# Combine logits of the last layer's slots made by transposing a copy of the slot logits, in place of a second multiplication

## Chip, cores and metric

The kernel runs on all 8 cores of one Trainium2 chip. Each core computes 4 of the 32 sequences from the patches to the output, with the same instructions and without talking to the others, so the cores differ only in their data and in how their clocks fall. The metric is the device time of the slowest core, in microseconds (us). Each core has TensorE (PE, matrix multiplication), VectorE (DVE), ScalarE (ACT), GpSimd (POOL) and SyncE (SP), which run on their own and wait for each other through semaphores.

## What is computed

The program is a transformer tower of four layers. The change lies in the last piece of the last layer, a soft mixture of experts: 37 tokens per sequence, 8 experts with 128 slots each, width 256.

```python
# _L3_ffn_ref
xn = rmsnorm(x, norm_gamma)
sn = rmsnorm(slot_embeds, slot_norm_gamma)
logits = jnp.einsum('bnd,esd->bnes', xn, sn)
dispatch = jax.nn.softmax(logits, axis=1)
b, n, e, s = logits.shape
combine = jax.nn.softmax(logits.reshape(b, n, e * s), axis=-1)
slots = jnp.einsum('bnd,bnes->besd', xn, dispatch)
h = jnp.einsum('besd,edh->besh', slots, w1) + b1[None, :, None, :]
h = jax.nn.gelu(h, approximate=False)
eo = jnp.einsum('besh,ehd->besd', h, w2) + b2[None, :, None, :]
eo = eo.reshape(b, e * s, DIM)
out = jnp.einsum('bmd,bnm->bnd', eo, combine)
```

One array of logits serves two softmaxes: `dispatch` runs over the tokens of a sequence, `combine` over all 1024 slots of a token.

## The kernel before

A core has 148 columns of tokens: 4 sequences of 37, or 2 tiles of 74 (`ROWS`), a tile being two sequences. `m.ps` is the accumulator memory, 8 banks of 512 words in each of 128 partitions. `m.wide(bank, n)` is a view of n blocks of 148 columns, two blocks to a bank, from that bank on.

The last layer is `layer3_ffn`. It calls `slot_weights`, which makes both softmaxes and brings them into the shapes that the experts need, and then `soft_experts`, which runs the 8 experts. All of it stands in one block: each engine has a list of instructions in the order in which the code was written, and only semaphores tie the lists together. No scheduler moves anything. An engine stops at the first wait that isn't met, and all that is written behind it waits too.

`slot_weights` goes like this:

- The tokens are normalised (`Normalise`) and transposed to `m.xT`, features on partitions. Eleven multiplications of a constant tile (L132) keep PE at work while the other engines do this.
- L2105: PE multiplies the slots with the tokens, 2 multiplications for each of 8 experts, so the logits stand with **slots on partitions** and 148 tokens per expert in banks 0 to 3. Every instruction of this kind shows as two records of PE in the trace. Semaphore `D_["scored"]` rises after experts 0 to 3 and again after 4 to 7.
- L2112: PE multiplies the same two arrays the other way round, so the logits stand with **tokens on partitions**: for each tile two halves of 512 slots, in banks 4 to 7, 8 instructions in all. `C_["scored"]` rises after each tile.
- DVE, for each half of the experts: maximum over tokens (L2188) and its subtraction (L2190), both read from banks 0 to 3, result in `disp`. Then for each tile the maximum over all slots (L2194), read from banks 4 to 7. Then sums (L2203, L2199) and copies of turned weights (L2097).
- ACT: exponential of each half of `disp` (L2149), the first two splits of `disp` in a rounded part and a rest (L2154), the exponential of each tile's combine logits with its sum (L2158), then the other six splits, and between them copies of turned weights (L2097, L2165, L2181).
- POOL makes the rest of each split (L2223).
- PE then turns the dispatch weights of each expert (L2121, `turn_dispatch`, 4 transposes each), which waits for POOL's rest, and the combine weights of each tile (L2129, `turn_combine`, 8 transposes each), which waits for ACT's exponential. The order is dispatch 0, 1, combine 0, dispatch 2, 3, 4, 5, combine 1, dispatch 6, 7, then the sums (L2140).

A transpose is one record of PE.

`soft_experts` begins with L2285 (`raise_pair`): the tokens times each expert's first weights. PE reaches it when its own list above is done. From there on PE is dense until the end of the kernel. `backT` is a buffer of `soft_experts` that nobody writes before its first expert is done.

Of the kernel before, what the change touches and what calls it, by code (L numbers as in the profile page):

```python
# [10 lines left out]
ACT = mybir.ActivationFunctionType  # L11
# [4 lines left out]
T = 37  # L16
NSEQ = 4
SEQ = 2
ROWS = SEQ * T
TILES = NSEQ // SEQ  # L20
COLS = ROWS * TILES
PAD_ROWS = 80
D = 256
KD = D // 128
E = 8
F = 1024
KF = F // 128
# [135 lines left out]
def tile_cols(t):  # L163
    return slice(t * ROWS, (t + 1) * ROWS)
# [1890 lines left out]
SL = 128  # L2055
# [3 lines left out]
STACK = PARTS * T  # L2059


def slot_weights(nc, m, slotsT, combT, csumT, to_slots, mean_scale, out_scale):

# [1 line left out]
    HALF = E // 2  # L2067
    with m.scope() as ctx:
        norm = Normalise(nc, m, ctx, "l3f_ln", scale=m.w["l3f_gamma"], group="l3f", rooted=True)
        disp = m.sbuf(ctx, "l3d_disp", [128, E, NSEQ, T])  # L2070
        parts = m.sbuf(ctx, "l3d_parts", [128, E, NSEQ, PARTS, T], F32R)
        d_mx = m.sbuf(ctx, "l3d_mx", [128, E, NSEQ])
        comb = m.sbuf(ctx, "l3c_comb", [ROWS, TILES, E, SL])
        c_mx = m.sbuf(ctx, "l3c_mx", [ROWS, TILES])
        csum = m.sbuf(ctx, "l3c_csum", [ROWS, TILES, E])
        D_ = {n: m.sem("l3d_" + n) for n in ("scored", "max_found", "shifted", "expd", "summed", "inverted", "high", "low",
                                             "turned")}
        kept = [m.sem("l3d_kept_scalar"), m.sem("l3d_kept_vector")]
        C_ = {n: m.sem("l3c_" + n) for n in ("scored", "max_found", "expd", "inverted", "csummed", "turned", "kept",
                                             "c_turned", "c_kept")}  # L2080
        m.slots_ready = (kept, D_["inverted"], C_["kept"], C_["c_kept"])

        def slot_logits(half):
            return m.wide(2 * half, HALF).rearrange("p e (s t) -> p e s t", t=T)

        def own(x, half):
            return x[:, HALF * half:HALF * (half + 1), :]

        def over_tokens(x):
            e, s = x.shape[1:]
            return x.rearrange("p e (s o) -> p e s o", o=1).broadcast_to([128, e, s, T])
# [5 lines left out]
        with m.block() as block:  # L2099
            @block.tensor  # L2100
            def _(pe):
                norm.tensor(pe)
                for e in range(E):
                    for k in range(KD):
                        mm = nc.tensor.matmul(m.wide(0, 8)[:, e, :], slotsT[:, k, e * SL:(e + 1) * SL], m.xT[:, k, :],  # L2105
                                              start=(k == 0), stop=(k == KD - 1))
                    if e % HALF == HALF - 1:
                        mm.then_inc(D_["scored"], 1)
                for t in range(TILES):
                    for j in range(2):  # L2110
                        for k in range(KD):
                            mm = nc.tensor.matmul(m.ps[:ROWS, 4 + 2 * t + j, :], m.xT[:, k, tile_cols(t)],  # L2112
                                                  slotsT[:, k, j * 512:(j + 1) * 512], start=(k == 0), stop=(k == KD - 1))
                    mm.then_inc(C_["scored"], 1)

                def turn_dispatch(e):
                    pe.wait_ge(D_["low"], e + 1)
                    if e >= 4:
                        pe.wait_ge(kept[e % 2], (e - 4) // 2 + 1)
                    for s in range(NSEQ):  # L2120
                        mm = nc.tensor.transpose(m.ps[:STACK, e % 4, s * SL:(s + 1) * SL],  # L2121
                                                 parts[:, e, s, :, :].rearrange("p c t -> p (c t)").bitcast(F32), m.ident[:, :])
                    mm.then_inc(D_["turned"], 1)

                def turn_combine(t):
                    pe.wait_ge(C_["expd"], t + 1)
                    for j in range(2):
                        for e in range(HALF):
                            mm = nc.tensor.transpose(m.ps[:, 4 + 2 * t + j, e * ROWS:(e + 1) * ROWS],  # L2129
                                                     comb[:, t, HALF * j + e, :], m.ident[:ROWS, :ROWS])  # L2130
                        mm.then_inc(C_["turned"], 1)

                for e in range(E):
                    turn_dispatch(e)
                    if e % HALF == 1:
                        turn_combine(e // HALF)
                pe.wait_ge(C_["csummed"], TILES)
                pe.wait_ge(C_["kept"], 3)
                for t in range(TILES):
                    mm = nc.tensor.transpose(m.ps[:E, 6, tile_cols(t)], csum[:, t, :], m.ident[:ROWS, :ROWS])  # L2140
                mm.then_inc(C_["c_turned"], 1)

            @block.scalar
            def _(act):
                norm.scalar(act)
                for half in range(2):
                    act.wait_ge(D_["shifted"], half + 1)
                    x = own(disp[:, :, :, :].rearrange("p e s t -> p e (s t)"), half)
                    nc.scalar.activation(x, x, ACT.Exp).then_inc(D_["expd"], 1)  # L2149

                def split_high(e):
                    act.wait_ge(D_["expd"], e // HALF + 1)
                    high = disp[:, e, :, :].rearrange("p s (o t) -> p s o t", o=1).broadcast_to([128, NSEQ, 2, T])
                    nc.scalar.activation(parts[:, e, :, 0:2, :], high, ACT.Copy).then_inc(D_["high"], 1)  # L2154

                def exp_combine(t):
                    act.wait_ge(C_["max_found"], t + 1)
                    nc.scalar.activation(comb[:, t, :, :].rearrange("p e s -> p (e s)"),  # L2158
                                         m.ps[:ROWS, 4 + 2 * t:6 + 2 * t, :].rearrange("p b s -> p (b s)"), ACT.Exp,
                                         bias=c_mx[:, t:t + 1], accum_out=out_scale[:, t:t + 1]).then_inc(C_["expd"], 1)  # L2160

                def keep_combine(t):
                    for j in range(2):
                        act.wait_ge(C_["turned"], 2 * t + j + 1)
                        nc.scalar.activation(combT[:, HALF * j:HALF * (j + 1), tile_cols(t)],  # L2165
                                             m.ps[:, 4 + 2 * t + j, :HALF * ROWS].rearrange("p (e n) -> p e n", e=HALF),
                                             ACT.Copy).then_inc(C_["kept"], 1)

                split_high(0)
                split_high(1)  # L2170
                exp_combine(0)
                exp_combine(1)
                for e in range(2, E):
                    split_high(e)
                    if e % 2 == 0:
                        keep(act, nc.scalar.copy, e - 2)
                    if e % HALF == 3:
                        keep_combine(e // HALF)
                keep(act, nc.scalar.copy, E - 2)
                act.wait_ge(C_["c_turned"], 1)  # L2180
                nc.scalar.activation(csumT[:, :], m.ps[:E, 6, :COLS], ACT.Copy).then_inc(C_["c_kept"], 1)  # L2181

            @block.vector
            def _(dve):
                norm.vector(dve)
                for half in range(2):
                    dve.wait_ge(D_["scored"], half + 1)
                    nc.vector.tensor_reduce(own(d_mx, half), slot_logits(half), AX.X, ALU.max).then_inc(D_["max_found"], 1)  # L2188
                    dve.wait_ge(D_["max_found"], half + 1)
                    nc.vector.tensor_tensor(disp[:, HALF * half:HALF * (half + 1), :, :], slot_logits(half),  # L2190
                                            over_tokens(own(d_mx, half)), ALU.subtract).then_inc(D_["shifted"], 1)
# [31 lines left out]
                    nc.gpsimd.tensor_tensor(parts[:, e, :, 2, :], disp[:, e, :, :], parts[:, e, :, 0, :],  # L2223
                                            ALU.subtract).then_inc(D_["low"], 1)

def soft_experts(nc, m, to_slots, combT, csumT, mean_scale, out_scale):

# [5 lines left out]
    HALF = F // 2  # L2235
    KH = KF // 2
    PER_EXPERT = 2 * NSEQ
    with m.scope() as ctx:
# [2 lines left out]
        ident = m.sbuf(ctx, "l3f_ident", [128, 128], F32R)  # L2241
        ident_rounded = m.sem("l3f_ident_rounded")
        hid = m.sbuf(ctx, "l3f_hid", [128, 2, F])
        backT = m.sbuf(ctx, "l3f_backT", [128, 2, KF, COLS])
        back = TurnBack(nc, m, ctx, "l3f", 7, 6)
        S = {n: m.sem("l3f_" + n) for n in ("upT_made", "high", "low", "turned", "raised", "gelued", "drawn", "back_kept",
                                            "lowered")}
# [198 lines left out]
def layer3_ffn(nc, m, slotsT):  # L2446
    with m.scope() as ctx:
        combT = m.sbuf(ctx, "l3f_combT", [128, E, COLS])
        csumT = m.sbuf(ctx, "l3f_csumT", [E, COLS])
        to_slots = m.sbuf(ctx, "l3f_to_slots", [STACK, E, NSEQ, SL], F32R)  # L2450
        mean_scale = m.sbuf(ctx, "l3f_mean_scale", [128, E, NSEQ])
        out_scale = m.sbuf(ctx, "l3f_out_scale", [ROWS, TILES])
        slot_weights(nc, m, slotsT, combT, csumT, to_slots, mean_scale, out_scale)
        soft_experts(nc, m, to_slots, combT, csumT, mean_scale, out_scale)


def store(nc, m, out):
# [186 lines left out]
```

## Time and profile before

| | us |
|---|---|
| median of 3 runs | 483.73 |
| lowest and highest | 483.56, 484.07 |
| the profiled execution's own time | 484.86 |
| span of its slowest core (core 6) | 483.1 |
| spans of the 8 cores | 477.3 to 483.1 |

The time of an execution is a little longer than the span of its slowest core: 484.86 against 483.1, so 1.8 us lie outside of the span. Times in the views count from the start of a core's span. "PEclk" or "granted clock" is the share of TensorE's full clock that was granted; 1.00 is 2.4 GHz and 0.50 is 1.2 GHz. Busy time of PE is modelled at its ends, so where instructions follow each other densely, the distance from start to start is the better price.

### The profile page before, as it was taken

The numbers are of one execution on the slowest core, as the hardware profiler recorded it, in microseconds if no ns is written. First come the engines' busy times: TensorE is split into PE (matmuls) and PEld (weight loads), VectorE is DVE, ScalarE is ACT, GpSimd is POOL, SyncE is SP. The second block draws the span as 40 slices with busy tenths as digits, with TensorE's granted clock in tenths as the row PEclk, the third lists the DMA queues.
The fourth block names the chain that finished last, engine by engine and source line by source line (L and its number), as shares of the span: only waits on it lengthen the run. The fifth ranks groups of instructions, "written<-read, shape, count | busy, mean of one in ns | idle before, by whom it ended". The sixth has DMA issues, their size and how long they took to land. (4 is left out here: it accounts for less than half of the span.)

```text
span 483.1 us, 8570 instructions; the slowest of 8 cores (477.3 to 483.1 us)
## 1 busy us (share of the span) xinstructions
PE 444.3 (92%) x3374; PEld 401.2 (83%) x3374; DVE 209.8 (43%) x524; ACT 188.4 (39%) x429; POOL 48.4 (10%) x52
## 2 busy tenths in 40 slices
PE   7897989988989999999888879799999999999995
PEld 5655858975868889999877866789999999999995
DVE  1393553546454466324149654544333333233321
ACT  3103031126244243435153202685554645545440
POOL 1081000100040031000005310200000000000000
PEclk8999999899799899999999999799999999999999
DMA  7991098065000005867850000000040413400000
GB/s 215 304 330 46 17 304 294 1 192 184 0 1 1 1 1 180 282 236 245 256 197 1 1 0 1 0 1 1 1 175 1 175 39 138 171 5 1 2 1 13
DMA packets 7231, 48.53 MB, mean 100 GB/s; under 512 B 852, under 2 KB 1384, under 8 KB 1800
## 3 DMA queue, kind: packets, MB, share of 16 engines
q1 hardware_dynamic: 6996, 47.75, 29.6%
q8 instruction: 27, 0.44, 0.4%
q10 hardware_dynamic: 196, 0.24, 0.2%
q14 instruction: 12, 0.10, 0.1%
HBM read 47.83 MB, written 0.15 MB: 99 GB/s over the span
## 5 line engine op out<-in xcount | busy, mean ns | idle before, releaser
L2393 ACT ACTIVATE l3f_hid<-ps,l3f_mean_scale 128x512 f32<-128x512 f32 x64 | 44.3, 692 | 54.2 <-PE ps L2309 54.2
L2319 PE MATMUL ps<-l3f_combT,l3f_hid 128*128 128x37 f32 x512 | 61.4, 278 | 0.0
L2319 PEld LDWEIGHTS ps<-l3f_combT,l3f_hid 128*128 128x128 f32 x512 | 59.8, 192 | 0.0
L132 PE MATMUL ps<-warm 128*128 128x128 f32 x368 | 51.6, 291 | 5.7 <-PEq L93 3.2
L132 PEld LDWEIGHTS ps<-warm 128*128 128x128 f32 x368 | 47.9, 204 | 8.2 <-issue 5.6
L2419 DVE SCALAR_TENSOR_TENSOR l3f_upT<-ps,pack_l3f,l3f_upT 128x148 fp32r<-128x148 f32 x64 | 20.8, 367 | 64.3 <-ACT l3f_upT L2384 64.3
L2285 PE MATMUL ps<-xT,ring 128*128 128x148 f32 x256 | 39.7, 300 | 0.8 <-DVE l3f_upT L2419 0.8
L2329 PE MATMUL ps<-l3f_backT,ring 128*128 128x148 f32 x256 | 38.5, 295 | 0.7 <-DVE l3f_backT L2428 0.7
L2297 PEld LDWEIGHTS ps<-l3f_ident,l3f_upT 128*111 128x111 f32 x256 | 34.9, 177 | 4.4 <-DVE l3f_upT L2419 0.6
L1607 PE MATMUL ps<-xT,ring 128*128 128x148 f32 x256 | 35.4, 299 | 0.9 <-ACT l2m_share L1680 0.9
L2384 ACT ACTIVATE l3f_upT<-ps,pack_l3f 128x296 fp32r<-128x296 f32 x64 | 29.3, 513 | 16.7 <-PE ps L2285 16.7
L2285 PEld LDWEIGHTS ps<-xT,ring 128*128 128x128 f32 x256 | 34.6, 194 | 1.0 <-DVE l3f_upT L2419 1.0
L1607 PEld LDWEIGHTS ps<-xT,ring 128*128 128x128 f32 x256 | 34.3, 198 | 1.1 <-ACT l2m_share L1680 1.1
L2329 PEld LDWEIGHTS ps<-l3f_backT,ring 128*128 128x128 f32 x256 | 33.9, 190 | 0.8 <-issue 0.7
L2297 PE MATMUL ps<-l3f_ident,l3f_upT 128*111 128x128 f32 x256 | 33.3, 252 | 0.5 <-DVE l3f_upT L2419 0.5
L1648 PE MATMUL ps<-l2m_hid,ring 128*128 128x148 f32 x256 | 33.5, 289 | 0.0
L1648 PEld LDWEIGHTS ps<-l2m_hid,ring 128*128 128x128 f32 x256 | 32.6, 190 | 0.2 <-issue 0.2
L1709 DVE TENSOR_TENSOR l2m_hid<-l2m_act_out,l2m_share 128x148 f32<-128x148 f32 x56 | 19.8, 362 | 29.5 <-ACT l2m_act_out L1686 29.2
L2309 PE MATMUL ps<-l3f_up,l3f_to_slots 111*128 111x512 f32 x64 | 31.3, 489 | 0.0
L2370 DVE CAST l3f_up<-ps 111x512 fp32r<-111x512 f32 x32 | 22.0, 686 | 18.2 <-PE ps L2297 18.1
L1686 ACT ACTIVATE l2m_act_out<-ps,pack_l2f 128x148 f32<-128x148 f32 x56 | 20.8, 384 | 16.0 <-PE ps L1607 7.3
L2428 DVE COPY l3f_backT<-ps 128x296 f32<-128x296 f32 x32 | 15.0, 467 | 23.3 <-PE ps L2319 23.3
(443 smaller groups left out, 642.0 us busy)
## 6 DMA issues: line engine op xcount, KB each, us to landing
ring<-in_experts_dram SPq DMA_DIRECT2D x36, 1024.0 KB, 8.8
pack_l2a<-in_pack_l2a_dram SPq DMA_DIRECT2D x1, 1684.0 KB, 21.3
pack_l<-in_pack_l_dram SPq DMA_DIRECT2D x1, 1662.0 KB, 16.4
pack_l3a<-in_pack_l3a_dram SPq DMA_DIRECT2D x1, 1299.0 KB, 11.9
pack_l2f<-in_pack_l2f_dram SPq DMA_DIRECT2D x1, 1072.0 KB, 23.0
pack_l3f<-in_pack_l3f_dram SPq DMA_DIRECT2D x1, 1058.0 KB, 14.1
pack_l0a<-in_pack_l0a_dram SPq DMA_DIRECT2D x1, 1025.0 KB, 10.9
ring<-in_tok_w_dram SPq DMA_DIRECT2D x2, 384.0 KB, 7.3
```

The source lines that it names most:

```text
L132: self.nc.tensor.matmul(self.ps[:, bank, :128], self.warm[:, :], self.warm[:, :], start=True, stop=True)
L1607: mm = self.nc.tensor.matmul(self.raised_in(c), self.w1(e)[:, k, f * 128:(f + 1) * 128], self.m.xT[:, k, :], start=(k == 0), stop=(k == KD ...
L1648: mm = nc.tensor.matmul(back.sums[:, d, :], self.w2(e)[:, f, d * 128:(d + 1) * 128], hid[:, e % 2, f, :], start=False, stop=(e == E - 1 an ...
L1686: nc.scalar.activation(act_out[:, c % 4, :], self.raised_in(c), ACT.Gelu_apprx_tanh, bias=b1[:, e, f:f + 1]).then_inc(S["gelued"], 1)
L2285: mm = nc.tensor.matmul(raised_token(e, f), w1(e)[:, k, f * 128:(f + 1) * 128], m.xT[:, k, :], start=(k == 0), stop=(k == KD - 1))
L2297: mm = nc.tensor.matmul(m.ps[:STACK, 2 + half, q * 128:(q + 1) * 128], upT[:, e % 2, half * KH + q, s, :, :].rearrange("p c t -> p (c t)") ...
L2309: nc.tensor.matmul(m.ps[:, half, :], to_slots[:STACK, e, s, :], up[:, n % 2, half * HALF:(half + 1) * HALF], start=True, stop=True).then_i ...
L2319: mm = nc.tensor.matmul(m.ps[:, 6, f * T:(f + 1) * T], hid[:, n % 2, f * 128:(f + 1) * 128], combT[:, e, s * T:(s + 1) * T], start=True, s ...
L2329: mm = nc.tensor.matmul(back.sums[:, d, :], w2(e)[:, f, d * 128:(d + 1) * 128], backT[:, e % 2, f, :], start=False, stop=(e == E - 1 and f ...
L2370: copy(up[:, n % 2, half * HALF:(half + 1) * HALF], m.ps[:STACK, 2 + half, :]).then_inc(up_kept[half], 1)
L2384: nc.scalar.activation(upT[:, e % 2, f, :, 0:PARTS:2, :], src, ACT.Identity, bias=b1[:, e, f:f + 1]).then_inc(S["high"], 1)
L2393: nc.scalar.activation(hid[:, n % 2, half * HALF:(half + 1) * HALF], m.ps[:, half, :], ACT.Gelu, scale=mean_scale[:, e, s:s + 1]).then_inc ...
```

## The change

The second multiplication goes. ACT copies the slot logits from banks 0 to 3 to on-chip memory, two experts at a time, into half of `backT` (called `raw`). PE transposes this copy, 128 slots by 74 tokens at a time, into banks 4 to 7, where the combine logits stood before in the same layout. DVE's maximum and subtraction of the dispatch softmax read the copy too, and wait for it. `backT` is made one level further out, so that both functions can use it. Semaphore `D_["scored"]` now rises after each pair of experts, and `C_["copied"]` after each copy.

```diff
+        raw = backT[:, 0, :, :]
...
         def slot_logits(half):
-            return m.wide(2 * half, HALF).rearrange("p e (s t) -> p e s t", t=T)
+            return own(raw, half).rearrange("p e (s t) -> p e s t", t=T)
...
-                    if e % HALF == HALF - 1:
+                    if e % 2 == 1:
                         mm.then_inc(D_["scored"], 1)
-                for t in range(TILES):
-                    for j in range(2):
-                        for k in range(KD):
-                            mm = nc.tensor.matmul(m.ps[:ROWS, 4 + 2 * t + j, :], m.xT[:, k, tile_cols(t)],
-                                                  slotsT[:, k, j * 512:(j + 1) * 512], start=(k == 0), stop=(k == KD - 1))
-                    mm.then_inc(C_["scored"], 1)
+                for pair in range(E // 2):
+                    pe.wait_ge(C_["copied"], pair + 1)
+                    for t in range(TILES):
+                        for e in (2 * pair, 2 * pair + 1):
+                            mm = nc.tensor.transpose(m.ps[:ROWS, 4 + 2 * t + e // HALF, e % HALF * SL:(e % HALF + 1) * SL],
+                                                     raw[:, e, tile_cols(t)], m.ident[:, :])
+                        if pair == E // 2 - 1:
+                            mm.then_inc(C_["scored"], 1)
...
                 norm.scalar(act)
+                for pair in range(E // 2):
+                    act.wait_ge(D_["scored"], pair + 1)
+                    nc.scalar.activation(raw[:, 2 * pair:2 * pair + 2, :], m.wide(pair, 2), ACT.Copy).then_inc(C_["copied"], 1)
                 for half in range(2):
                     act.wait_ge(D_["shifted"], half + 1)
...
                 norm.vector(dve)
                 for half in range(2):
-                    dve.wait_ge(D_["scored"], half + 1)
+                    dve.wait_ge(C_["copied"], 2 * (half + 1))
                     nc.vector.tensor_reduce(own(d_mx, half), slot_logits(half), AX.X, ALU.max).then_inc(D_["max_found"], 1)
...
-        backT = m.sbuf(ctx, "l3f_backT", [128, 2, KF, COLS])
...
+        backT = m.sbuf(ctx, "l3f_backT", [128, 2, KF, COLS])
+        slot_weights(nc, m, slotsT, combT, csumT, to_slots, mean_scale, out_scale, backT)
+        soft_experts(nc, m, to_slots, combT, csumT, mean_scale, out_scale, backT)
```

PE's list in `slot_weights`, before (`xn` are the normalised tokens, `l3f_slotsT` the slots, `l3d_parts` the split dispatch weights, `l3c_comb` the combine weights):

```order
L377 MATMUL ps<-ident,xn 128x74 x4
L2105 MATMUL ps<-xT,l3f_slotsT 128x148 x16
L2112 MATMUL ps<-l3f_slotsT,xT 74x512 x8
L2121 MATMUL ps<-ident,l3d_parts 111x128 x8
L2129 MATMUL ps<-ident,l3c_comb 128x74 x8
```

and after the change:

```order
L377 MATMUL ps<-ident,xn 128x74 x4
L2106 MATMUL ps<-xT,l3f_slotsT 128x148 x16
L2114 MATMUL ps<-ident,l3f_backT 74x128 x16
L2124 MATMUL ps<-ident,l3d_parts 111x128 x8
L2132 MATMUL ps<-ident,l3c_comb 128x74 x8
```

Eight instructions of 512 columns gave way to sixteen transposes of 128 columns; what stands before and behind them is the same.

ACT's list from the normalised tokens on, before:

```order
L390 ACTIVATE xT<-ps,pack_l3f 128x148
L2149 ACTIVATE l3d_disp<-l3d_disp 128x592 x2
L2154 ACTIVATE l3d_parts<-l3d_disp 128x4x74 x2
L2158 ACTIVATE l3c_comb,l3f_out_scale<-ps,l3c_mx 74x1024 x2
L2154 ACTIVATE l3d_parts<-l3d_disp 128x4x74
```

and after:

```order
L390 ACTIVATE xT<-ps,pack_l3f 128x148
L2151 ACTIVATE l3f_backT<-ps 128x296 x4
L2155 ACTIVATE l3d_disp<-l3d_disp 128x592 x2
L2160 ACTIVATE l3d_parts<-l3d_disp 128x4x74 x2
L2164 ACTIVATE l3c_comb,l3f_out_scale<-ps,l3c_mx 74x1024 x2
L2160 ACTIVATE l3d_parts<-l3d_disp 128x4x74
```

Four copies stand ahead of the first exponential; no table load came in. DVE's list keeps its order, with the two maxima and subtractions reading `l3f_backT` in place of `ps`.

## Rows read from the trace of the kernel before

**Rows 1.** View of the cores: span of each and mean granted clock.
```profile
core 3: 477.3 us, clock 0.980
core 6: 483.1 us, clock 0.972
```
**Rows 2.** Chain that ended last, in order of time, core 6: start, length, what.
```profile
289.68 4.29 PE ps L2105 x32
293.98 6.88 PE ps L2112 x16
300.88 1.23 DVE l3c_mx L2194
302.13 1.20 ACT l3c_comb L2158 x2
...
306.05 2.05 PE ps L2121 x8
308.10 0.99 PE ps L2129 x8
...
311.10 2.79 PE ps L2285 x16
```
**Rows 3.** Timeline, core 6: start, length, engine, instruction, count, idle time before it.
```profile
292.00 0.78 DVE L2188 TENSOR_REDUCE l3d_mx<-ps 128x16 f32<-128x592 f32 x1 [2.37 <-PE ps L2105]
...
294.01 0.78 DVE L2188 TENSOR_REDUCE l3d_mx<-ps 128x16 f32<-128x592 f32 x1 [0.43 <-PE ps L2105]
...
294.82 0.78 DVE L2190 TENSOR_TENSOR l3d_disp<-ps,l3d_mx 128x592 f32<-128x592 f32 x1
...
295.63 0.70 ACT L2149 ACTIVATE l3d_disp<-l3d_disp 128x592 f32<-128x592 f32 x1 [1.32 <-DVE l3d_disp L2190]
...
296.23 0.78 ACT L2154 ACTIVATE l3d_parts<-l3d_disp 128x296 fp32r<-128x296 f32 x2
...
300.68 1.04 PE L2121 MATMUL ps<-ident,l3d_parts 128*111 128x128 f32 x8
...
304.28 1.56 PE L2121 MATMUL ps<-ident,l3d_parts 128*111 128x128 f32 x8 [2.05 <-POOL l3d_parts L2223]
```
**Rows 4.** Groups by tile and line, core 6: the nearest rows to what is new.
```profile
L693 ACT ACTIVATE l3f_sumsT<-ps x1: 417/417/417, 477.9 to 477.9; 128x296 f32<-128x296 f32 x1
L702 PE MATMUL ps<-ident,l3f_sumsT x4: 273/273/306, 478.4 to 478.7; 128*74 128x128 f32 x4
L2203 DVE TENSOR_REDUCE l3f_mean_scale<-l3d_disp x2: 755/757/759, 302.6 to 306.5; 128x16 f32<-128x592 f32 x2
```
**Rows 5.** Stretches of core 6: length, busy of PE, PEld, DVE, ACT, POOL, clock, DMA.
```profile
304.00:306.00 2.00, 1.43 (x8) 0.97 (x8) 0.62 (x2) 2.00 (x7) 1.17 (x3) 0.90 0.00 0
306.00:308.00 2.00, 1.95 (x9) 1.95 (x10) 1.25 (x2) 1.33 (x4) 0.91 (x2) 0.50 0.00 0
...
312.00:314.00 2.00, 1.88 (x13) 1.66 (x12) 0.01 (x1) 0.99 (x3) 0.00 (x0) 0.89 0.00 0
```
**Rows 6.** Stretches of core 3, same columns.
```profile
300.00:302.00 2.00, 1.86 (x9) 1.40 (x10) 0.36 (x2) 2.00 (x7) 0.94 (x2) 0.76 0.00 0
...
304.00:306.00 2.00, 1.90 (x18) 1.70 (x17) 2.00 (x5) 1.41 (x3) 0.46 (x1) 0.89 0.00 0
```
**Rows 7.** Timeline of PE: turning and first group of L2285 on core 3, L2285 on core 6.
```profile
299.98 3.81 PE L2121 MATMUL ps<-ident,l3d_parts 128*111 128x128 f32 x16 [2.05 <-POOL l3d_parts L2223]
...
305.83 2.23 PE L2285 MATMUL ps<-xT,ring 128*128 128x148 f32 x16
...
310.89 2.99 PE L2285 MATMUL ps<-xT,ring 128*128 128x148 f32 x16
...
314.70 2.28 PE L2285 MATMUL ps<-xT,ring 128*128 128x148 f32 x16 [0.82 <-DVE l3f_upT L2419]
```
**Rows 8.** Records of L2285 on cores 3 and 6: count, ns min/median/max, starts.
```profile
L2285 PE MATMUL ps<-xT,ring x256: 289/289/393, 305.8 to 441.1; 128*128 128x148 f32 x128
...
L2285 PE MATMUL ps<-xT,ring x256: 289/289/542, 310.9 to 447.0; 128*128 128x148 f32 x128
```

More of the change, by code:

```diff
@@ L2059, with slot_weights @@
 STACK = PARTS * T
-def slot_weights(nc, m, slotsT, combT, csumT, to_slots, mean_scale, out_scale):
+def slot_weights(nc, m, slotsT, combT, csumT, to_slots, mean_scale, out_scale, backT):
     HALF = E // 2
@@ L2078, in slot_weights @@
         kept = [m.sem("l3d_kept_scalar"), m.sem("l3d_kept_vector")]
-        C_ = {n: m.sem("l3c_" + n) for n in ("scored", "max_found", "expd", "inverted", "csummed", "turned", "kept",
+        C_ = {n: m.sem("l3c_" + n) for n in ("copied", "scored", "max_found", "expd", "inverted", "csummed", "turned", "kept",
                                              "c_turned", "c_kept")}
@@ L2224, in _, with soft_experts @@
                                             ALU.subtract).then_inc(D_["low"], 1)
-def soft_experts(nc, m, to_slots, combT, csumT, mean_scale, out_scale):
+def soft_experts(nc, m, to_slots, combT, csumT, mean_scale, out_scale, backT):
     FIRST = 10
@@ L2452, in layer3_ffn @@
         out_scale = m.sbuf(ctx, "l3f_out_scale", [ROWS, TILES])
-        slot_weights(nc, m, slotsT, combT, csumT, to_slots, mean_scale, out_scale)
-        soft_experts(nc, m, to_slots, combT, csumT, mean_scale, out_scale)
+        backT = m.sbuf(ctx, "l3f_backT", [128, 2, KF, COLS])
+        slot_weights(nc, m, slotsT, combT, csumT, to_slots, mean_scale, out_scale, backT)
+        soft_experts(nc, m, to_slots, combT, csumT, mean_scale, out_scale, backT)
 def store(nc, m, out):
```

## The prediction

> **What bounds the kernel now.** I read the spans of the cores first [rows 1]: all eight run the same list, core 6 ends last at 483.1 us, core 3 first at 477.3. Then the chain of work that ended last, in order of time [rows 2]. The reader should see that the second multiplication, L2112, stands in it with all its length: 6.88 us, straight behind L2105, and that DVE's second maximum (300.88) starts the moment PE is done. Third the timeline of the same stretch [rows 3]: DVE has finished the dispatch softmax at 295.6 and stands idle until L2112 gives it a tile. So in this stretch PE is the bound, then a short chain DVE, ACT, POOL, then PE again, which from 306.05 on turns weights until the experts start (L2285). The experts follow densely to the end of the kernel, and the DMA share is 0.00 in the stretches around [rows 5], so no load is what the experts wait for at their start. What is saved ahead of L2285 is therefore saved at the end, on every core alike.
>
> **The change, step by step, on core 6.**
>
> 1. Removed: 8 multiplications, 6.88 us of PE [rows 2].
>
> 2. Added on PE: 16 transposes, each 74 columns of weights and 128 moving. The same form is L702, whose four start 0.1 us apart and take 0.273 each [rows 4]; the transposes of L2121 at full clock take 1.04 us for 8 [rows 3], so with 0.272 for one, (1.04 - 0.27)/7 = 0.11 from start to start. I take 0.12: 16 x 0.12 = 1.9 us. On PE alone the swap is thus worth 6.9 - 1.9 = 5.0 us. That it isn't the gain shows from what is late next.
>
> 3. Added on ACT: 4 copies of 128x296 out of the accumulator memory. The row of just this form is L693, 0.417 us [rows 4]. Three of them run while PE is still at L2105, whose pairs of experts are done 1.0 us apart (two halves of two pairs reach DVE at 292.00 and 294.01, [rows 3]). Only the last stands on the path: PE ends L2105 at 293.98, the copy runs from about 294.01 to 294.43.
>
> 4. Added waits. DVE's maximum of each half now waits for a copy in place of PE: 0.42 + 0.03 us later, first half at 292.45, second at 294.46. Everything on DVE is queued behind it. ACT's first exponential is queued behind the fourth copy (294.45 in place of 293.6), which nobody waits for then. PE's last four transposes wait for the fourth copy, which is there at 294.43 while the first twelve run until 295.3, so that wait costs nothing; the cover for it is 0.8 us. Reading from on-chip memory in place of the accumulators: L2203 reads as much from there in 0.757 us against 0.78 [rows 3, 4], so I change nothing.
>
> 5. What is late next is DVE. Second maximum 294.46 to 295.24, subtraction to 296.05 (0.78 each plus 0.03 between, [rows 3]). The transposes end at 293.8 + 15 x 0.12 + 0.27 = 295.9, ahead of that. Then L2194 for both tiles back to back, 1.22 each plus 0.03 [rows 2]: 296.08 to 297.30 and 297.33 to 298.55. Before, the second ended at 302.11.
>
> 6. ACT: exponential of the second half at 296.07 (0.70), two splits (0.78 together) until 297.45, combine exponential of tile 0 until 298.65 (1.20, [rows 2]), so the second begins at 298.65, a little after DVE's 298.57. Before it began at 302.13. The chain behind it, split 2, POOL's rest, turning from expert 2 on, is the same instructions in the same order: it starts **3.5 us** earlier.
>
> 7. PE in between. Dispatch 0 and 1 can be turned from 297.7 on, combine 0 from 298.65, both before split 2 reaches PE at about 300.8, even at half clock. There 8 dispatch transposes take 2.05 us as the view shows them, 0.23 from start to start, and 8 combine transposes 0.99 [rows 2, 5]: 1.8 + 1.0 = 2.8 us from 297.7, done at 300.5. Cover 0.3 us.
>
> 8. The clock. A mean of 0.90 over 304 to 306 is 0.4 us at 0.50, so on core 6 the clock fell at 305.6, some 1.3 us into the turning that had followed 2.05 us of idle PE [rows 3, 5]. After the change PE works less ahead of that point: from 295.9 to 300.8 it has 1.6 us of work. I expect the fall before 300.8. Then the turning of experts 2 and 3 is at half clock too, 8 x 0.23 = 1.84 us. Before, at full clock and waiting for POOL within, the same 8 held PE from 304.28 to the next start at 306.05, 1.77 us [rows 2, 3], so 0.1 us of it shows. From expert 4 on core 6 was at half clock before. Cost **0.1 us**, up to 0.3 on a core that fell later.
>
> Sum: 3.5 - 0.1 = 3.4 us. The profiled execution's 484.86 becomes 481.5; it lay 1.1 above the median of the runs. From the median: 483.73 - 3.4 = **480.3 us**. A copy that is 0.1 us longer loses 0.1; if DVE reads a little faster from on-chip memory, as L2203 does, 0.1 is won. Bounds of steps 1 to 7 together: 3.0 (the transposes priced like multiplications, two records each, which ends them at 297.8 and lets the second L2194 wait 0.5) to 3.7.
>
> The uncertain term is the clock. It came back at 304.5 on core 3, while PE was still turning [rows 6], and the first group of L2285 took 2.23 us; on core 6 it came back at 312.4, in L2285, which took 2.99 [rows 5, 7]. From the end of L2105 (PE's last one ends 0.17 us behind the first start of L2112) core 3 reached L2285 in 16.2 us and core 6 in 16.9 [rows 2, 7]. So a late return costs 0.75 + 0.75 = 1.5 us. Four cores (0, 1, 2, 6) show records of L2285 of 542 ns, half clock, and four none above 393 [rows 8]. I assume that the slowest core has it before and after.
>
> **Rivals.**
>
> A. The clock comes back late everywhere. The mechanism: PE has no multiplication, only transposes and idle time, from 293.98 until L2285 at about 307.5, 13.5 us in place of 10.0. If transposes don't lift the clock, it stays at 0.50 through the whole first group of L2285: twice 2.23 less, for the ends, a little, 4.4 us in place of 2.99, and some of the second group, 0.2. That gives 483.73 - 3.4 + 1.6 = 481.9 us. For it: four cores had the late return, in L2285. Against it: on core 3 the clock rose at 304.5 with nothing but transposes since 299.98 [rows 6, 7], 1.3 us ahead of its first L2285, and the three other cores without a slow L2285 [rows 8] were up by then too. The Trainium skill, "TensorE: Matmul & The Clock Gate", Part 4 (PE-mode transpose), says that the full clock doesn't engage for transposes, since they don't count as busy in the same way. By that rule all eight cores would be in this case; core 3's return speaks against it. I give it 16%.
>
> B. The clock falls so early that it is back earlier too. PE is dense from 300.8 on, and if the low stretch has begun by 298 it may end before L2285 on the slow core as on core 3: 1.5 us more gain, 478.8 us. 13%.
>
> C. The whole 5.0 us of PE arrive. DVE would have to take 1.6 us less for its two maxima and one subtraction; no row points to it. 478.7, 3%.
>
> D. Slower. The one mechanism is A carried on: the clock stays at half through the first expert's multiplications, because PE there waits for DVE between groups (0.82 us of idle before the second, [rows 7]). At half clock each us of work costs one more. The first group adds 1.4, the second, 2.28 us, adds 2.0, and what follows it about 2 more: 5.4 in all, 483.7 - 3.4 + 5.4 = 485.7 us. It decides once the work done at half clock behind the present return adds more than 3.4 us. Against it: on core 6, where the return was late, the second group ran at full clock (2.28 us as against 2.23 for as many). 4%.
>
> E. Nothing arrives, because the chain behind was held by something that the view doesn't show, such as the weights of the first expert. The ring's items for this layer were loaded long before, at a DMA share of 0.00 here [rows 5]. 483.7 us, 4%.
>
> **How the numbers follow.** The forecast, 480.3 with 479.6 to 481.1 as its own range, has 60%. A 16, B 13, C 3, D 4, E 4. The range for 8 in 10 takes in the forecast and the nearer part of B and A, some 80 in all: 478.8 to 482.1. Within 0.2% (1 us, about what a measurement of this kernel can tell from no change) is E and the edge of A: 5%. Slower 4%, faster 91%.
>
> **What would show it.** In the profile after: L2112's place is taken by 16 transposes in under 2 us that end at about 2 us behind L2106 (step 2); four copies of 0.42 us, the last right behind L2106 (3); the two L2200 rows on DVE back to back with no idle between (5), where before 2.2 us lay between them; the second combine exponential 4.7 us after L2106 ends, before 8.15 (6); PE idle ahead of expert 2's turning, 0.3 us at half clock and 1.5 at full (7); the granted clock at 0.50 before that turning starts (8); the first L2290 some 13.5 us after L2106's end on a core with late return and 12.8 on the others, before 16.9 and 16.2. It would be wrong if the clock is still low at the second group of L2290, if the copies take 0.8 us or more, or if L2290 waits for its weights.

## The result and the profile after

The changed kernel takes 478.74 us (median of 4 runs, 477.77 to 479.78), the kernel before 483.71 (4 runs, 483.56 to 484.07). The ratio is 0.9895, 95% interval 0.9879 to 0.9911: 5.0 us faster, and just outside the range of the prediction. Two more timings gave 0.9882 (0.9849 to 0.9915) and 0.9910 (0.9879 to 0.9941). In some executions of every kernel a group of cores had a granted clock under 0.95 and took some per cent longer, and such cores, and for the times such executions, are left out everywhere. The profiled execution took 479.11 us, the span of its slowest core, now core 4, is 477.3.

The chain that ended last, core 4, in order of time (start, length, what), answers to [rows 2]:

```profile
289.12 4.31 PE ps L2106 x32
...
293.45 0.43 ACT l3f_backT L2151
...
293.90 0.78 DVE l3d_mx L2194
...
294.70 0.79 DVE l3d_disp L2196
...
295.51 0.70 ACT l3d_disp L2155
296.21 0.68 ACT l3d_parts L2160 x2
296.89 2.18 ACT l3c_comb L2164 x4
299.07 0.35 ACT l3d_parts L2160
...
299.49 0.48 POOL l3d_parts L2229
...
300.01 3.96 PE ps L2124 x16
303.97 0.99 PE ps L2132 x8
```

PE's 6.88 us behind the slots' multiplication are gone from the chain. In their place stand the last copy, DVE's maximum and subtraction, and then ACT, which works from 295.51 to 299.4 without a pause. The timeline of core 4 shows what lies beside it, as [rows 3] did:

```profile
293.25 1.91 PE L2114 MATMUL ps<-ident,l3f_backT 128*74 128x128 f32 x16
293.45 0.42 ACT L2151 ACTIVATE l3f_backT<-ps 128x296 f32<-128x296 f32 x1 [0.59 <-PE ps L2106]
...
295.40 2.34 DVE L2200 TENSOR_REDUCE l3c_mx<-ps 74x1 f32<-74x1024 f32 x2
...
296.80 1.09 ACT L2164 ACTIVATE l3c_comb<-ps,l3c_mx 74x1024 f32<-74x1024 f32 x1
297.15 0.93 PEld L2124 LDWEIGHTS ps<-ident,l3d_parts 128*111 128x111 f32 x8 [2.25 <-POOL l3d_parts L2229]
...
297.88 1.09 ACT L2164 ACTIVATE l3c_comb<-ps,l3c_mx 74x1024 f32<-74x1024 f32 x1
...
300.01 3.96 PE L2124 MATMUL ps<-ident,l3d_parts 128*111 128x128 f32 x16 [0.86 <-POOL l3d_parts L2229]
...
306.01 2.23 PE L2290 MATMUL ps<-xT,ring 128*128 128x148 f32 x16
...
309.05 2.28 PE L2290 MATMUL ps<-xT,ring 128*128 128x148 f32 x16 [0.82 <-DVE l3f_upT L2424]
```

The 16 transposes take 1.91 us, the copies 0.42, and the two combine maxima run as one block with no idle before it. To compare cores and kernels, I count from the first PE instruction behind the slots' multiplication (L2112 before, L2114 after). Before, on core 6, that start is 293.81:

```profile
293.81 7.03 PE L2112 MATMUL ps<-l3f_slotsT,xT 128*74 128x512 f32 x16
```

In these counts, for the slowest core of each:

| | before, core 6 | after, core 4 | difference |
|---|---|---|---|
| second combine exponential starts | 8.32 | 4.63 | 3.69 |
| turning of expert 2 starts | 10.47 | 6.76 | 3.71 |
| experts' first group starts | 17.08 | 12.76 | 4.32 |
| experts' second group starts | 20.89 | 15.80 | 5.09 |

The chain brings 3.7 us, and a further 1.4 come between the turning of expert 2 and the second group, where no instruction was changed. From the second group to the last instruction both kernels take the same, 168.2 to 168.4 us on every core. The stretches of core 4 (length, busy of PE, PEld, DVE, ACT, POOL, clock, DMA) show where they come from, beside [rows 5]:

```profile
296.00:298.00 2.00, 0.85 (x7) 0.85 (x8) 1.74 (x2) 2.00 (x6) 0.90 (x2) 1.00 0.00 0
298.00:300.00 2.00, 1.15 (x11) 0.93 (x9) 1.68 (x3) 2.00 (x5) 0.47 (x1) 0.57 0.00 0
300.00:302.00 2.00, 1.99 (x9) 1.95 (x10) 0.81 (x1) 1.93 (x6) 0.94 (x2) 0.50 0.00 0
...
304.00:306.00 2.00, 2.00 (x18) 1.92 (x17) 1.99 (x3) 1.24 (x3) 0.47 (x1) 0.72 0.00 0
306.00:308.00 2.00, 2.00 (x18) 2.00 (x16) 0.72 (x3) 1.33 (x5) 0.00 (x0) 1.00 0.00 0
```

The clock still falls to half and stays there for 6.8 us, as on core 6 before. But it falls at 298.3 (a mean of 0.57 over 298 to 300 is 1.7 us at 0.50), ahead of the turning of expert 2, and is back at 305.1, ahead of L2290. Before, it fell 1.3 us into that turning and came back inside the experts' first group, which took 2.99 us in place of 2.23. In this execution the first group takes 2.22 or 2.23 us on all eight cores, and no record of L2290 on core 4 is above 393 ns:

```profile
L2290 PE MATMUL ps<-xT,ring x256: 289/289/393, 306.0 to 441.3; 128*128 128x148 f32 x128
```

### The profile page after: what moved, and what is told of

It reads as the page before. It is cut to its first block and busy times, and to the rows that moved or that the text cites. A ratio compares the mean times of both kernels' runs of the same rounds, so it can differ in the third digit from the quotient of the medians.

```text
span 477.3 us, 8574 instructions; the slowest of 8 cores (469.5 to 477.3 us)
## 1 busy us (share of the span) xinstructions
PE 438.4 (92%) x3374; PEld 399.9 (84%) x3374; DVE 209.6 (44%) x524; ACT 189.6 (40%) x433; POOL 48.3 (10%) x52
## 5 line engine op out<-in xcount | busy, mean ns | idle before, releaser
L2290 PE MATMUL ps<-xT,ring 128*128 128x148 f32 x256 | 38.9, 296 | 0.8 <-DVE l3f_upT L2424 0.8
L2290 PEld LDWEIGHTS ps<-xT,ring 128*128 128x128 f32 x256 | 33.8, 190 | 1.0 <-DVE l3f_upT L2424 1.0
L2375 DVE CAST l3f_up<-ps 111x512 fp32r<-111x512 f32 x32 | 21.9, 686 | 18.2 <-PE ps L2302 18.1
## 6 DMA issues: line engine op xcount, KB each, us to landing
pack_l3f<-in_pack_l3f_dram SPq DMA_DIRECT2D x1, 1058.0 KB, 12.6
```

Source lines behind the costliest of these rows:

```text
L2290: mm = nc.tensor.matmul(raised_token(e, f), w1(e)[:, k, f * 128:(f + 1) * 128], m.xT[:, k, :], start=(k == 0), stop=(k == KD - 1))
L2375: copy(up[:, n % 2, half * HALF:(half + 1) * HALF], m.ps[:STACK, 2 + half, :]).then_inc(up_kept[half], 1)
```

## Experiments

Two theories stood against each other. **Theory 1**: chain 3.7 us, clock 1.3 us, the latter because the low stretch begins earlier in the work and so ends earlier. **Theory 2**: the chain only, and the rest is luck in where the low stretch fell. Line numbers in the rows are each kernel's own; "filled" means that multiplications of the constant tile, whose result nobody reads, were written into PE's list.

### The changed kernel again (e1, g1)

> The changed kernel once more, to see how its cores spread. Theory 1 (chain and clock): of the 5.0 us, 3.7 come from the chain of DVE and ACT, which starts the turning of expert 2 earlier, and 1.3 from TensorE's clock, whose low stretch now begins ahead of that turning and is over ahead of the first multiplications of the experts (L2290). Then on nearly every core L2290 starts about 12.8 us behind the first L2114 and its first group takes 2.23 us, and the ratio stays at 0.9895 within 0.002. Theory 2 (chain and luck): the low stretch falls as it likes; then some cores show a first group of about 3.0 us as four did in the kernel before, and the ratio comes nearer to 0.992.

Measured: ratio 0.9882 (0.9849 to 0.9915). The first group takes 2.22 or 2.23 us on all eight cores and starts at 12.76 to 12.78 on five of them, at 13.18 to 13.25 on three. Core 2 is one of these three. Its clock fell latest, at 6.1, and was back at 12.9, just ahead of the first group:

```profile
301.16 2.22 PE L2290 MATMUL ps<-xT,ring 128*128 128x148 f32 x16
```

The later repetition:

> The changed kernel again, beside the two below on the same chip. Chain 3.7 and clock 1.3 us for the slowest core: 5.0 below the kernel before. Averaged over all undisturbed cores the clock's part is only 0.5 (before 1.3 us of loss, after 0.8), so the mean span of a core should be 4.2 us shorter; if it is again 5.4 shorter, something ahead of the changed stage is faster too.

It gave 0.9910 (0.9879 to 0.9941), and again eight first groups of 2.22 or 2.23 us. So on 24 cores of three executions none returned late, where four of eight did before. Theory 2 would need about half of them late; it is out. The mean start of the second group is 15.88 on these 24 cores and 20.17 on the eight before: 4.3 us for an average core, 5.1 for one that had returned late. The mean span of a core over all timings is 478.1 us before (198 cores) and 473.1 after (124 cores), 5.0 shorter, with a standard error of 0.3. (The timing of e1 gave 5.3 and that of g1 4.4, where 4.2 was expected.)

The 0.7 us above 4.3 don't come from this stage or from what follows it, which is as long in both kernels. They lie ahead, where both kernels have the same instructions. The traces show what moves a core there: how long its clock was at 0.50 before. Cores with 3.4 us of that reached the stage at 284.8 to 286.3, cores with 20.5 us at 292.7 to 293.8, whichever kernel they ran. The profiled cores before had 14.5 us of it on average, those after 10.0. Why the amounts differ isn't known; that it is chance isn't shown. The two slowest cores had 20.5 us each.

### PE's gaps filled with multiplications (e2), with transposes (e3)

```diff
                 for e in range(E):
+                    if e == 0:
+                        m.keep_warm(8, 2)
+                    if e == 2:
+                        m.keep_warm(4, 3)
                     turn_dispatch(e)
```

> The changed kernel with PE's two idle stretches filled by multiplications of the constant tile that nobody reads: 8 (1.8 us) between the transposes of the copy and the turning of expert 0, 4 (0.9 us) ahead of the turning of expert 2. Theory 1: the clock doesn't fall ahead of expert 2; if it stays at 1.00 until L2290, that starts 12.1 to 12.3 us behind the first L2114 in place of 12.8, so 0.5 us less in all; if the low stretch only moves later, L2290 starts at 13.0 to 13.5 with a first group of 3.0, and the time rises by 1 us over the changed kernel. Theory 2 expects no change within 0.3 us.

In e3 each multiplication is replaced by two transposes of the constant tile:

```diff
+                    if e == 0:
+                        for _ in range(16):
+                            nc.tensor.transpose(m.ps[:, 2, :128], m.warm[:, :], m.ident[:, :])
+                    if e == 2:
+                        for _ in range(8):
+                            nc.tensor.transpose(m.ps[:, 3, :128], m.warm[:, :], m.ident[:, :])
```

> The same with 16 and 8 transposes of the constant tile in place of the 8 and 4 multiplications, as long in all. If transposes hold the clock up as multiplications do, it shows the same clock and time as the kernel filled with multiplications. If they don't count, the clock falls where it does in the changed kernel or earlier, and L2290 starts 12.8 us or later behind the first L2114.

Measured: e2 0.9873 (0.9825 to 0.9920), e3 0.9868 (0.9829 to 0.9907). The clock is 1.00 throughout this stage on all eight cores of both. PE's timeline on core 2 of e2:

```profile
293.09 1.91 PE L2114 MATMUL ps<-ident,l3f_backT 128*74 128x128 f32 x16
294.84 1.95 PE L132 MATMUL ps<-warm 128*128 128x128 f32 x16
...
298.48 1.10 PE L132 MATMUL ps<-warm 128*128 128x128 f32 x8
299.87 1.51 PE L2124 MATMUL ps<-ident,l3d_parts 128*111 128x128 f32 x8 [0.28 <-POOL l3d_parts L2233]
...
305.18 2.23 PE L2294 MATMUL ps<-xT,ring 128*128 128x148 f32 x16
```

and the stretches of core 7 of e3, filled with transposes:

```profile
294.00:298.00 4.00, 3.75 (x35) 3.51 (x34) 3.58 (x4) 2.94 (x7) 0.90 (x2) 1.00 0.00 0
298.00:302.00 4.00, 3.27 (x29) 2.62 (x28) 3.04 (x4) 4.00 (x11) 1.46 (x4) 1.00 0.00 0
302.00:306.00 4.00, 3.41 (x32) 3.01 (x31) 3.50 (x7) 2.96 (x8) 1.33 (x3) 1.00 0.00 0
```

Expert 2 still starts at 6.77, so the filling costs nothing. The first group starts at 12.07 to 12.09 on all 16 cores, 0.7 earlier than in the changed kernel (12.1 to 12.3 and 0.5 were expected). The ratios of e2 and e3 can't be told from the 0.9882 of the changed kernel beside them. And transposes hold the clock up just as multiplications do: PE of e3 has nothing else for 12 us. They bring it back too: on all 24 cores of the changed kernel it rose to 1.00 again while PE had run nothing but transposes since the slots' multiplication. The Trainium skill says that the full clock doesn't engage for transposes ("TensorE: Matmul & The Clock Gate", Part 4, PE-mode transpose). Here the measurement decides against it, for these 4-byte transposes.

### The kernel before with its gap filled (e4)

```diff
                 for e in range(E):
+                    if e == 2:
+                        m.keep_warm(8, 3)
                     turn_dispatch(e)
```

> The kernel before, with 8 multiplications of the constant tile (1.8 us) in PE's idle 2.05 us ahead of the turning of expert 2, and nothing else changed. Theory 1: the clock's part of the gain can be had without the change: the clock stays up, L2285 starts 15.9 to 16.3 us behind the first L2112 on every core in place of 17.1 on four of them, its first group takes 2.23 us, and the time is 1.0 to 1.5 us below the kernel before (about 482.5). Theory 2: no difference from the kernel before.

Measured: 0.9976 (0.9960 to 0.9992), 1.2 us faster; in this stage the clock stays at 1.00 on all eight cores, and the first group starts at 15.78 or 15.79 on all of them, 0.1 us below what was expected. PE on core 4:

```profile
293.59 7.03 PE L2112 MATMUL ps<-l3f_slotsT,xT 128*74 128x512 f32 x16
...
301.84 2.00 PE L132 MATMUL ps<-warm 128*128 128x128 f32 x16
304.05 1.52 PE L2121 MATMUL ps<-ident,l3d_parts 128*111 128x128 f32 x8 [0.21 <-POOL l3d_parts L2225]
...
309.38 2.23 PE L2287 MATMUL ps<-xT,ring 128*128 128x148 f32 x16
312.42 2.28 PE L2287 MATMUL ps<-xT,ring 128*128 128x148 f32 x16 [0.82 <-DVE l3f_upT L2421]
```

The second group starts at 18.83. Against 15.13 in e2, both at full clock, the chain alone is 3.7 us. The clock costs the kernel before 20.89 - 18.83 = 2.1 us on core 6, and 1.3 on the average of its eight cores. It costs the changed kernel 15.80 - 15.13 = 0.7. The difference, 1.4 us on a slow core and 0.6 on an average one, is the clock's part of the gain.

The times alone wouldn't show this split. Filled against filled they are 4.9 us apart (medians 482.50 for e4, 477.63 for e2), not 3.7, because which core is slowest depends on the clock ahead of the stage too. That can be taken out by setting each core's span against its low time, 2 x (1 - granted clock) x span. The 78 cores of e4 and the 130 of e2, e3 and g2 below then lie on two parallel lines 3.6 us apart, with a standard error of 0.1.

### One gap filled, the other left (f1, f2)

> Only the first idle stretch of PE is filled (8 multiplications between the transposes of the copy and the turning of expert 0); 1.1 us of idle ahead of expert 2 is left, half of what the kernel before had there. If the length of one gap decides, no fall, L2290's first group 12.1 us behind the first L2114 on all cores; if any gap in a stretch of transposes is enough, the clock falls during the dense turning, as in the kernel before, and L2290 starts at 12.4 to 13.2, on some cores with a first group of 3.0.

> Only the second idle stretch is filled (4 multiplications ahead of expert 2); the first, 2.0 us without anything on PE, stays. If the first gap is what brings the clock down in the changed kernel (there it fell 4.2 to 5.9 us behind the first L2114), it falls at the same place here and L2290 starts at 12.2 to 13.1. If both gaps together do it, no fall and 12.1.

f1 has the `e == 0` lines of e2 alone, f2 the `e == 2` lines. Each ran once, so the stage is read and not the total. (The times were 476.06 and 479.50 us; f1 is the shorter because seven of its eight cores had no more than 6.8 us of low clock ahead of the stage.) In f1 the clock never fell on three cores. On five it fell at 8.2 to 8.6, inside the dense turning as before. Two of them were back by 12.0, and their first group started at 12.6 and 12.7. Three came back at 15.0 to 15.2, with the first group at 13.4. Core 2 is one of these three, PE's timeline:

```profile
292.12 1.51 PE L2124 MATMUL ps<-ident,l3d_parts 128*111 128x128 f32 x8 [1.22 <-POOL l3d_parts L2231]
293.89 2.04 PE L2124 MATMUL ps<-ident,l3d_parts 128*111 128x128 f32 x8 [0.26 <-POOL l3d_parts L2231]
...
298.72 3.12 PE L2292 MATMUL ps<-xT,ring 128*128 128x148 f32 x16
302.67 2.28 PE L2292 MATMUL ps<-xT,ring 128*128 128x148 f32 x16 [0.82 <-DVE l3f_upT L2426]
```

A first group of 3.12 us, and the second at 17.32, 1.5 us later than in the changed kernel with its early fall. This is theory 1's mechanism in one row: less idle time, but a later fall, a later return, and on these three cores a longer stage. In f2 the clock fell at 4.5 to 4.9 on seven cores and was back at 7.9 to 8.3. On these seven the first group started at 12.86 or 12.87, as PE's timeline on core 0 explains:

```profile
299.12 2.00 PE L132 MATMUL ps<-warm 128*128 128x128 f32 x8
300.92 1.77 PE L2124 MATMUL ps<-ident,l3d_parts 128*111 128x128 f32 x12
```

The filling met a clock already at half, took 2.00 us in place of 1.10, and pushed expert 2 from 6.77 to 7.67. So with either gap left open the clock falls on most cores, and filling the later one doesn't pay when the clock has fallen ahead of it.

### Transposes twice, copies twice (f3, f4)

```diff
-                        for e in (2 * pair, 2 * pair + 1):
+                        for e in (2 * pair, 2 * pair, 2 * pair + 1, 2 * pair + 1):
```

> Each transpose of the copy is made twice: 16 more, 1.8 us more of PE. By the chain theory the 1.8 us are hidden as far as DVE isn't ready: tile 0 is complete at 3.3 us behind the first L2114, where DVE in the changed kernel starts its combine maximum at 2.15, so the chain is 1.2 us later and the turning of expert 2 starts at 7.9 to 8.0 in place of 6.77. If PE were the bound in this stretch, the whole 1.8 would show (8.5).

```diff
+                    nc.scalar.activation(disp[:, 2 * pair:2 * pair + 2, :, :].rearrange("p e s t -> p e (s t)"),
+                                         m.wide(pair, 2), ACT.Copy)
                     nc.scalar.activation(raw[:, 2 * pair:2 * pair + 2, :], m.wide(pair, 2), ACT.Copy).then_inc(C_["copied"], 1)
```

> ACT makes each copy twice, the first time into the dispatch array, which is overwritten later: 4 more of 0.42 us. Only the last stands on the path: the whole chain of DVE and ACT is 0.4 us later, the turning of expert 2 starts at 7.2 us in place of 6.77. If the copies were hidden altogether 6.77, if all four counted 8.4.

Timeline of core 0 of f3, then of core 3 of f4:

```profile
292.93 3.66 PE L2114 MATMUL ps<-ident,l3f_backT 128*74 128x128 f32 x32
...
296.18 2.35 DVE L2200 TENSOR_REDUCE l3c_mx<-ps 74x1 f32<-74x1024 f32 x2 [1.03 <-PE ps L2114]
...
300.72 1.51 PE L2124 MATMUL ps<-ident,l3d_parts 128*111 128x128 f32 x8 [1.29 <-POOL l3d_parts L2229]
...
307.32 3.06 PE L2290 MATMUL ps<-xT,ring 128*128 128x148 f32 x16
```

```profile
293.93 0.42 ACT L2151 ACTIVATE l3d_disp<-ps 128x296 f32<-128x296 f32 x1 [0.28 <-PE ps L2106]
294.25 0.41 ACT L2153 ACTIVATE l3f_backT<-ps 128x296 f32<-128x296 f32 x1
...
300.81 3.97 PE L2124 MATMUL ps<-ident,l3d_parts 128*111 128x128 f32 x16 [0.37 <-POOL l3d_parts L2231]
```

In f3, 1.75 us more of PE make DVE wait 1.03, and expert 2 starts at 7.79: 1.02 later. The other 0.7 are hidden, as the chain theory says, though it comes 0.1 below the expected 7.9 to 8.0. The last row shows what else 1.0 us does: the late return is back. On cores 0, 5 and 6 the clock fell at 9.3 to 9.4 and the first group took 3.06 to 3.10 us. On the five others the low stretch lasted 3.4 us and the return came in time, but on three of them the clock fell once more at 21.9 to 22.0, within the experts. Why it fell there isn't shown. In f4 expert 2 starts at 7.08, 0.31 later: of four copies one counts, and a second copy right behind its like adds only 0.31 (it starts at 294.25, the one before it at 293.93), not the 0.4 expected. Step 3 of the prediction holds.

### Filled, and timed again; the splits first (g2, g3)

> The changed kernel with both idle stretches filled by multiplications, timed once more: 0.7 us below the changed kernel on a core, 0.5 to 1.0 in the time; the mean span of a core 5.0 us below the kernel before.

g3 moves the first two splits on ACT ahead of the second exponential, and fills differently:

```diff
+                exp_dispatch(0)
                 split_high(0)
                 split_high(1)
+                exp_dispatch(1)
                 exp_combine(0)
...
+                    if e == 2:
+                        m.keep_warm(5, 3)
                     turn_dispatch(e)
+                    if e == 1:
+                        m.keep_warm(5, 3)
```

> Filled, and ACT makes the first two splits ahead of the second exponential of the dispatch weights, so that the combine exponential of tile 0 starts 0.1 to 0.2 us earlier and the first idle stretch of PE goes; 5 and 5 filling multiplications ahead of the turning of combine tile 0 and of expert 2. Expected 0.1 us below the kernel filled alone, L2290's first group 12.0 us behind the first transpose of the copy; no clock below 1.00 behind the slots' multiplication. If the chain from DVE (4.49) and not ACT (4.63) decides, 0.1 is all.

Measured: g2 0.9874 (0.9838 to 0.9911), g3 0.9891 (0.9856 to 0.9926), and the changed kernel beside them 0.9910. In the stage, g2's first group starts at 12.07 to 12.09 as in e2, and g3's at 11.98 or 11.99, the 0.1 us expected. In g3 0.7 us of idle were left ahead of the turning of expert 0, and the clock stayed at 1.00 on all eight cores. In the times g2 is 1.8 us below the changed kernel (medians 477.49 and 479.25), where 0.5 to 1.0 was expected, but in the earlier timing the filled kernel was only 0.1 below (477.63 and 477.70). The intervals overlap, and so do those of g2 and g3. What is shown is the stage: 0.7 us for the filling on most cores, up to 1.2 on those that fell later, whatever the total adds.

## Why the prediction was wrong

Point by point, on its own steps:

- Steps 1 to 4 held: 1.91 us for the transposes (1.9), 0.42 for a copy (0.417), DVE's second maximum 0.65 behind the first transpose (0.65), no wait of PE for the last copy. The Trainium skill ("PSUM — Partial Sum Buffer", PSUM bank collisions raise a hardware error) gives a reason why DVE should not read the accumulators while ACT copies them: two engines must not touch one bank in the same partitions at a time. No run here shows that, and a version in which DVE reads the accumulators beside ACT wasn't tried.
- Steps 5 and 6 were a little too dear. I expected the second combine exponential at 4.84 and it came at 4.63. ACT decides that, as in step 6: the first one began at 3.55 in place of 3.64, and the second followed 1.08 behind it in place of 1.20. DVE's maxima took 2.34 together in place of 2.47, and began 0.1 before the subtraction had ended, no wait standing between them. They were done at 4.49, so their speed brought nothing. The chain brought 3.7 in place of 3.5. Which engine is late there was right: it is DVE, then ACT, and not PE, so 1.3 of the 5.0 us that PE saved stayed hidden; rival C is out, though its time was close.
- Step 7 held: the turning of experts 0 and 1 began at 3.90 (3.89), and 0.86 us of idle lay ahead of expert 2, between the 0.3 and 1.5 foretold.
- Step 8 is the one that failed, with the sentence that ends the sum: "I assume that the slowest core has it before and after". The fall came ahead of expert 2, as I wrote, but I priced only what that costs at the front (0.1 us) and left the return where it was. It moved too: rival B, held at 13%, happened on all 24 cores. B wanted the fall by 298 on core 6's times, which is 4.2 in these counts. It came at 4.2 to 6.1 and still left room, as the return, at 12.9 at the latest, lay ahead of the first group on every core. The term was -0.1 and measured +1.4 us on the slow core.
- Rival A (late return everywhere) is out: no core did it, and e3 shows that transposes hold the clock. Rivals D and E didn't happen: the second group ran at full clock on every core, and the gain arrived.

The range ended at B's middle, 478.8, and the median was 478.74, between runs of 477.77 and 479.78. By the time alone that miss is within what runs differ by, and C's 478.7 would fit as well; it is the stage that shows B. For the slow core the stage gives 3.7 + 1.4 = 5.1 us. Its span fell by 5.8, since core 4 also reached the stage 0.6 us earlier (293.25 against 293.81), which the change didn't touch. For the average core 4.3 us are from the stage and 0.7 lie ahead of it, as said above.

## What to carry to other kernels

When PE saves time ahead of a softmax, follow the chain that becomes late next, add its rows up, and then look at where PE's idle time goes: a low clock that starts and ends within a stretch that waits anyway is cheap, and one that ends in dense multiplications is paid twice, in the stretch before them and in them. Where a gap can't be closed, work for nobody in it can hold the clock up, transposes as well as multiplications, but here only when it stood in both idle stretches, the first one included. By itself, without any other change, it gave 1.2 us to the kernel before.

## What the runs showed that I had not expected

- More work made a stage shorter, and less idle time made it longer. Filling only the first gap gave 13.4 on three cores, against 12.77 with both gaps open on most and 12.08 with both filled.
- The low stretches of this stage come in two lengths, 3.4 us and 6.8 us. Before, they were 3.4 on four cores and 6.8 on four; in the changed kernel 6.8 on 23 of 24 cores, yet cheaper: 0.75 us on average against 1.3.
- A block of two equal reductions on DVE takes 2.34 us where two apart take 1.22 each, and equal copies on ACT follow each other 0.31 to 0.32 us apart though each shows as 0.42: 0.1 us of each is not paid again behind its like.
